# Experts 4 to 7 of a macaron block: their w1 is shifted by GpSimd instead of TensorE, and two gate rows are fetched ahead of the last weights

## The chip, the cores and the metric

The kernel runs on one Trainium2 chip, on all 8 cores. Each core computes one of the 8 sequences; nothing is exchanged between cores. The metric is the device time of the slowest core in microseconds (us). A profile is one execution, recorded on its slowest core (core 0 here).

## The reference

For each sequence `x` of 512 tokens by 128 features, in float32:

```
x = x + 0.5 * ffn(layernorm(x))
x = x + attention(layernorm(x))
x = x + 0.5 * ffn(layernorm(x))

ffn(x):   probs = softmax(x @ gate_w.T + gate_b)        # 8 experts, the best two are kept
          h = relu(x @ w1[e] + b1[e])                   # 128 -> 512
          y = h @ w2[e] + b2[e]                         # 512 -> 128
          out = sum over e of gate[e] * y
```

All 8 experts are computed for all tokens; a gate of zero drops the other six.

## The kernel before, in words

**Two-part numbers.** A float32 product is made of three faster matmuls: each operand is split into a rounded part (`hi`) and the rest (`lo`), and hi*hi, hi*lo and lo*hi are summed in PSUM. So every weight has to be split before its first use. ScalarE (ACT) rounds it (`round_part`, L646), and VectorE (DVE, for w1, `split_part`, L1299) or GpSimd (POOL, for w2, L516) subtracts. A part has a number n: 2e is w1 of expert e, 2e+1 is w2 of expert e.

**The shifted w1.** The kernel's features sum to zero over the 128 inputs (layer norm), so only 127 of them are carried, and the row of the last is used for a constant 1 that brings the bias. For that, the last row of w1 is subtracted from the other 127. Before the change TensorE (PE) does it for all experts: `project_weights` (L914) multiplies the loaded w1, in `stage`, by the constant matrix `less_last`, into a free PSUM bank, in plain float32. ACT and DVE then read the shifted w1 from PSUM.

**Units.** Each of the two FFNs is a loop over 32 units; a unit is half of an expert for half of the tokens, or a quarter of an expert for all of them. Every engine has its own program with the same loop, and its order inside a unit is written out by hand. In unit u PE runs the first matmuls of block u (`mm1`, L796, L797, L801), then small jobs (`misc`), then the second matmuls of block u-3 (`mm2`, L775 to L777; `LAG` is 3). ACT rounds block u (`hh`, L594), DVE subtracts (`hl`, L1152). Three PSUM banks hold the results of `mm1`, so `mm1` of block u waits until `hl` of block u-3 is made. In the first FFN experts 4, 5, 6 and 7 come first in units 16, 18, 20 and 22.

**Tables of units.** `PROJECT_UNIT` says in which unit PE shifts w1 of an expert, `HI_UNIT` in which unit ACT rounds a part (ahead of `hh` of that unit) and, for w1, DVE subtracts (behind `hl`), `POOL_LO` in which unit POOL subtracts for w2. POOL also adds gated expert outputs (`add_gated`, L524), each after DVE has made them (`gate_y`, L1176).

**Loads.** One queue, that of SyncE (SP), issues nearly all transfers, in program order: `load_part` (L408 for w1, L410 for w2, 256 KB each), the attention's weights (L452 to L455), and then `gate_rows`. This stores the gates to DRAM (L423), waits for the store, and fetches one gate row for each block that needs it, copied to all partitions (L429), each behind a wait that its buffer is free. `row_loaded` tells DVE that the row is there.

Of the kernel before, what the change touches and what calls it, by code (L numbers as in the profile page):

```python
# [36 lines left out]
P = 128  # L37
# [122 lines left out]
Z_BANK = [z_bank(v) for v in range(2 * UNITS)]  # L160

SCALE_UNITS, JOIN_UNITS, ROUND_UNITS, LO_UNITS = (8, 9, 10, 11, 12, 14, 15), (18, 20, 21), (20, 22, 23), (24, 25)
PROJECT_UNIT = {1: 1, 2: 2, 3: 5, 4: 9, 5: 11, 6: 13, 7: 15}
HI_UNIT = {1: 1, 2: 2, 3: 4, 4: 3, 5: 7, 6: 6, 7: 9, 8: 10, 9: 11, 10: 12, 11: 13, 12: 14, 13: 15, 14: 16, 15: 17}
POOL_LO = {1: 1, 3: 4, 5: 7, 7: 9, 9: 12, 11: 14, 13: 16, 15: 18}


def need(eng, sem, count):
# [14 lines left out]
def macaron(nc, x_d, gamma_d, wq_d, wkv_d, wo_d, gw_d, gb_d, w1_d, b1_d, w2_d, b2_d, out_d):  # L183
    with ExitStack() as ctx:
# [77 lines left out]
        kvs = place("stage", HG, FF).rearrange("p (k f) -> p k f", k=HG)  # L262


        numA, denA = (place("stage", HEADS, NP, DH).rearrange("p (h a e) -> p h a e", h=HEADS, a=NP) for _ in range(2))
        numB, denB = (place("stage", HG, NQ, DH).rearrange("p (k j e) -> p k j e", k=HG, j=NQ) for _ in range(2))
        den, rden, onT = (place("stage", TH) for _ in range(3))
# [37 lines left out]
            ("gam_ready", "attn_scaled", "wu_zeroed", "wu_joined", "wk_step", "attn_rounded", "wkv_ready", "wu_ready"))  # L305
        z_done, h_hi, h_lo = sem("z_done"), sem("h_hi"), sem("h_lo")
        less_last_ready, b1_col_zeroed, b1_col_ready = sem("less_last_ready"), sem("b1_col_zeroed"), sem("b1_col_ready")
        w_projected = [sem(f"w_projected{e}") for e in range(E)]
        gwb_loaded, gb_loaded = sem("gwb_loaded"), sem("gb_loaded")
        b2_loaded, ones_set, b1_full, b1_hi, b1_lo, b1_placed, gw_shifted = (  # L310
            sem(n) for n in ("b2_loaded", "ones_set", "b1_full", "b1_hi", "b1_lo", "b1_placed", "gw_shifted"))
# [51 lines left out]
            return z_banks[Z_BANK[v]]  # L363

        def projected(e):
            return (Q_bank, y[:, 1, :], N[:, :], Q_bank, M[:, :], Q_bank, M[:, :], Q_bank)[e]

        def sum_of(i):
            return Q_tok if i == 2 * NH - 1 else M_tok

        def source_of(n):
            return projected(parts[n][1]) if parts[n][0] == 1 else stage[:, n, :]

        def tokens(q):

# [24 lines left out]
        def _(sp):  # L400
# [3 lines left out]
            def load_part(n):  # L404
                assert n > 0
                w, e = parts[n]
                if w == 1:
                    sp.dma_start(stage[:, n, :], w1_d[e, :, :]).then_inc(w_loaded[n], 16)  # L408
                else:
                    sp.dma_start(stage[:, n, :].rearrange("p (k d) -> p k d", k=KC),  # L410
                                 w2_d[e, :, :].rearrange("(k p) d -> p k d", p=P)).then_inc(w_loaded[n], 16)
# [4 lines left out]
                sp.dma_start((w1h, w1l)[n][P - 1:P, COLUMN_EXPERTS:E, :].rearrange("o e (k p) -> o (e k) p", k=KC).bitcast(F32),  # L416
                             b1r[COLUMN_EXPERTS * KC:E * KC, n, :].bitcast(F32)).then_inc(b1_placed, 16)

            def gate_rows(r):

                t = slice(ROUTES[r][1] * P, ROUTES[r][2] * P)
                sp.wait_ge(gT_plain, r + 1)
                sp.dma_start(gates_dr[:, t], gTp[QUAD:QUAD + E, t]).then_inc(gates_stored[r], 16)  # L423
                sp.wait_ge(gates_stored[r], 16)
                for q in range(ROWS_FROM[r], ROWS_FROM[r + 1]):
                    if q not in SELECTED:
                        e = ORDER[q][1]
                        need(sp, gy_done, q - ROW_RING + 1)
                        sp.dma_start(gate[:, q % ROW_RING, 0:width(q)],  # L429
                                     gates_dr[e:e + 1, tokens(q)].to_broadcast([P, width(q)])  # L430
                                     ).then_inc(row_loaded[q % ROW_RING], 16)
# [21 lines left out]
            sp.dma_start(wq[:, :, :], wq_d.rearrange("p (h i) -> p h i", h=HEADS)).then_inc(attn_loaded, 16)  # L453
            sp.dma_start(wkv[:, :], wkv_d).then_inc(attn_loaded, 16)
            sp.dma_start(wo[:, :], wo_d).then_inc(wo_loaded, 16)  # L455
            for e in (5, 6, 7):
                load_part(2 * e)
                load_part(2 * e + 1)
            gate_rows(0)
            gate_rows(1)  # L460
            gate_rows(2)
            store(0)
            store(1)
            sp.wait_ge(stored, 16 * NH)
# [2 lines left out]
        def _(pool):  # L467
# [45 lines left out]
            def split_part(n):  # L513
# [2 lines left out]
                pool.tensor_tensor(part_lo[n][rows], stage[rows, n, :], part_hi[n][rows].bitcast(F32),  # L516
                                   ALU.subtract).then_inc(w_lo[n], 1)

            def add_gated(q):
                if not added(q):  # L520
                    return
                pool.wait_ge(gy_done, q + 1)
                need(pool, acc_done, adds_before(q))
                pool.tensor_tensor(acc[:, tokens(q)], acc[:, tokens(q)], gy[:, q % 2, 0:width(q)],  # L524
                                   ALU.add).then_inc(acc_done, 1)
# [28 lines left out]
            def ffn(f):  # L554
                for u in range(UNITS + LAG + 2):
                    if f == FFN1:
                        for n in range(PARTS):
                            if POOL_LO.get(n) == u:
                                split_part(n)
                        if u == 3:  # L560
                            constants()
                        if u in JOIN_UNITS:
                            join_weights(JOIN_UNITS.index(u))
                        if u in LO_UNITS:
                            attention_lo(LO_UNITS.index(u))
                        if u == 29:
                            inverse_deviation(LN_ATTN)
                    elif u == 6:
                        inverse_deviation(LN2 + 1)
                    for q in range(len(ORDER)):  # L570
                        if ffn_of(q) == f and gate_unit(q) == u:
                            add_gated(q)
                    if f == FFN1 and u == 27:
                        for n in range(PARTS):
                            pool.wait_ge(w_lo[n], 1)
                        pool.memset(phk[:, :, :, FA + FB_ONE + 1:FF], 0.0).then_inc(attn_cst, 1)
                        pool.memset(numA, 0.0).then_inc(attn_cst, 1)
                        pool.memset(denA, 0.0).then_inc(attn_cst, 1)
# [11 lines left out]
        def _(act):  # L590
# [48 lines left out]

            def round_part(n):  # L640
                rows = rows_of(n)
                if parts[n][0] == 1:
                    act.wait_ge(w_projected[parts[n][1]], 1)
                else:
                    act.wait_ge(w_loaded[n], 16)
                act.activation(part_hi[n][rows], source_of(n)[rows, :], ACT.Copy).then_inc(w_hi[n], 1)  # L646
# [126 lines left out]
        def _(pe):  # L773
# [125 lines left out]
            def project_weights(e):  # L899
# [3 lines left out]
                elif e == 2:  # L903
                    pe.wait_ge(xT_lo, LN1 + 2)
                elif e == 3:
                    pe.wait_ge(w_lo[0], 1)
                elif e == 4:
                    pe.wait_ge(gT_plain, 1)
                elif e == 5:
                    pe.wait_ge(row_ready, 1)  # L910
                elif e > 5:
                    pe.wait_ge(w_lo[2 * (e - 2)], 1)
                pe.wait_ge(w_loaded[2 * e], 16)
                mm = pe.matmul(projected(e), less_last[:, :], stage[:, 2 * e, :], start=True, stop=(e >= COLUMN_EXPERTS))  # L914
                if e == 0:
# [2 lines left out]
                if e < COLUMN_EXPERTS:  # L918
                    for k in range(KC):
                        mm = pe.matmul(projected(e)[:, k * P:(k + 1) * P], b1_col[:, e, k, :], ident[:, :],  # L920
                                       start=False, stop=(k == KC - 1))
                mm.then_inc(w_projected[e], 1)

            def gate_rows(i):

# [15 lines left out]
            def centre_weights():  # L941
# [1 line left out]
                pe.wait_ge(wk_step, 2)  # L943
                pe.wait_ge(attn_scaled, 3)
                pe.wait_ge(centre_ready, 1)
                pe.wait_ge(w_lo[2 * (E - 2)], 1)
                pe.matmul(M[:, 0:KVW], centre[:, :], wkv_f, start=True, stop=True).then_inc(wkv_centred, 1)

            def keys_values(g):
# [2 lines left out]
                                                  (xTh, xTl, (raw_hi, 1), (raw_lo, 1)))  # L952
                if g == 0:
                    pe.wait_ge(wkv_ready, 1)
                    pe.wait_ge(w_lo[2 * (E - 1)], 1)
                else:
                    pe.wait_ge(v_copied, HC)
                tok = [slice(g * TH + c * P, g * TH + c * P + P) for c in range(HC)]
# [96 lines left out]

            def misc(f, u):
                if f == FFN1:
                    for e in range(1, E):
                        if PROJECT_UNIT[e] == u:
                            project_weights(e)  # L1060
                for i, q in enumerate(PAIRS):
# [457 lines left out]
```

## Time and profile before

| | us |
|---|---|
| median of 3 runs | 146.63 (146.49 to 146.76) |
| the profiled execution | 146.29 |
| its span, first to last instruction, slowest core | 144.2 |
| spans of the 8 cores | 143.4 to 144.2 |
| busy in the span: PE | 137.7 (95%) |
| busy in the span: DVE | 100.6 (70%) |
| busy in the span: ACT | 69.9 (49%) |
| busy in the span: POOL | 47.8 (33%) |

The time of an execution is a little more than the span, as it holds the start and the end of the program. Times in the rows below count from the first instruction. A row of the timeline gives start, duration, engine, line, operation, output and inputs; matmuls are pipelined, so the distance between starts says more than the duration of one. Busy shares are means over stages with different limits, and the granted clock of TensorE is given as a share of full speed.

### The profile page before, as it was taken

The numbers are of one execution on the slowest core, as the hardware profiler recorded it, in microseconds if no ns is written. First come the engines' busy times: TensorE is split into PE (matmuls) and PEld (weight loads), VectorE is DVE, ScalarE is ACT, GpSimd is POOL, SyncE is SP. The second block draws the span as 40 slices with busy tenths as digits, with TensorE's granted clock in tenths as the row PEclk, the third lists the DMA queues.
The fourth block names the chain that finished last, engine by engine and source line by source line (L and its number), as shares of the span: only waits on it lengthen the run. The fifth ranks groups of instructions, "written<-read, shape, count | busy, mean of one in ns | idle before, by whom it ended". The sixth has DMA issues, their size and how long they took to land.

```text
span 144.2 us, 2865 instructions; the slowest of 8 cores (143.4 to 144.2 us)
## 1 busy us (share of the span) xinstructions
PE 137.7 (95%) x1038; PEld 117.5 (81%) x1038; DVE 100.6 (70%) x256; ACT 69.9 (49%) x141; POOL 47.8 (33%) x73
## 2 busy tenths in 40 slices
PE   6999999999999999998899999999799999999992
PEld 6687977777789999987778678689799998788991
DVE  2649996575876866976794655997599747557482
ACT  3146648776764654353665164163434544343410
POOL 7507223346296394349340010001222014032130
DMA  3569897282010251230000000005000056300102
GB/s 110 108 180 232 211 293 198 29 170 60 0 41 9 36 62 41 41 36 0 0 5 0 0 5 2 5 2 57 16 5 0 5 88 106 102 15 22 36 0 73
DMA packets 10119, 8.65 MB, mean 60 GB/s; under 512 B 1458, under 2 KB 8306, under 8 KB 10106
## 3 DMA queue, kind: packets, MB, share of 16 engines
q1 hardware_dynamic: 9962, 8.22, 25.9%
q10 hardware_dynamic: 144, 0.26, 0.5%
q8 instruction: 8, 0.13, 0.4%
q14 instruction: 5, 0.04, 0.1%
HBM read 8.16 MB, written 0.29 MB: 59 GB/s over the span
## 4 chain that ended last, share of the span: by engine, by line
PE 72%; issue 16%; DVE 5%; POOL 4%; ACT 1%; POOLq 0%; DVEq 0%
PE z L796 6%; PE y L776 5%; PE y L777 5%; PE y L775 5%; PE z L801 5%; PE z L797 5%; PE N L775 3%; PE Q L914 3%; PE N L776 3%; PE N L777 3%; PE y L1101 3%; PE DEN L801 2%; PE DEN L796 2%; PE DEN L797 2%; PE N L991 2%
## 5 line engine op out<-in xcount | busy, mean ns | idle before, releaser
L594 ACT ACTIVATE hh<-z 128x512 fp32r<-128x512 f32 x46 | 27.6, 599 | 34.3 <-PE z L801 34.0
L1152 DVE SCALAR_TENSOR_TENSOR hl<-z,hh 128x512 fp32r<-128x512 f32 x46 | 31.5, 687 | 16.9 <-ACT hh L594 16.3
L524 POOL TENSOR_TENSOR acc<-acc,gy 128x256 f32<-128x256 f32 (+1 forms) x18 | 16.6, 924 | 40.0 <-DVE gy L1176 40.0
L775 PE MATMUL y<-hh,w2h 128*128 128x256 f32 (+1 forms) x72 | 24.2, 336 | 0.0
L796 PE MATMUL z<-xTh,w1h 128*128 128x256 f32 (+1 forms) x76 | 22.4, 313 | 0.3 <-DVE w1l L1299 0.3
L776 PE MATMUL y<-hl,w2h 128*128 128x256 f32 (+1 forms) x72 | 21.9, 304 | 0.0
L777 PE MATMUL y<-hh,w2l 128*128 128x256 f32 (+1 forms) x72 | 21.9, 304 | 0.0
L797 PE MATMUL z<-xTh,w1l 128*128 128x256 f32 (+1 forms) x76 | 21.6, 303 | 0.0
L801 PE MATMUL z<-xTl,w1h 128*128 128x256 f32 (+1 forms) x76 | 18.1, 303 | 0.0
L1152 DVE SCALAR_TENSOR_TENSOR hl<-DEN,hh 128x512 fp32r<-128x512 f32 x18 | 12.4, 690 | 7.8 <-ACT hh L594 7.6
L594 ACT ACTIVATE hh<-DEN 128x512 fp32r<-128x512 f32 x18 | 10.8, 600 | 11.0 <-PE DEN L801 10.8
L516 POOL TENSOR_TENSOR w2l<-stage,w2h 128x512 fp32r<-128x512 f32 x8 | 10.3, 1295 | 16.7 <-ACT w2h L646 16.7
L796 PEld LDWEIGHTS z<-xTh,w1h 128*128 128x128 f32 x76 | 14.3, 188 | 1.9 <-issue 0.6
L470 POOL TENSOR_TENSOR rstd<-var,mhalf 128x2 f32<-128x2 f32 x6 | 4.2, 700 | 33.1 <-DVE var L1206 27.1
L775 PEld LDWEIGHTS y<-hh,w2h 128*128 128x128 f32 x72 | 13.5, 188 | 1.9 <-issue 0.7
L776 PEld LDWEIGHTS y<-hl,w2h 128*128 128x128 f32 x72 | 13.6, 189 | 1.7 <-issue 1.2
L797 PEld LDWEIGHTS z<-xTh,w1l 128*128 128x128 f32 x76 | 14.3, 188 | 0.7
L777 PEld LDWEIGHTS y<-hh,w2l 128*128 128x128 f32 x72 | 13.6, 188 | 0.7
L801 PEld LDWEIGHTS z<-xTl,w1h 128*128 128x128 f32 x76 | 12.1, 188 | 0.7
L775 PE MATMUL N<-hh,w2h 128*128 128x256 f32 (+1 forms) x32 | 10.8, 339 | 0.0
L776 PE MATMUL N<-hl,w2h 128*128 128x256 f32 (+1 forms) x32 | 9.8, 308 | 0.0
L777 PE MATMUL N<-hh,w2l 128*128 128x256 f32 (+1 forms) x32 | 9.8, 307 | 0.0
(233 smaller groups left out, 283.2 us busy)
## 6 DMA issues: line engine op xcount, KB each, us to landing
stage<-in_w SPq DMA_DIRECT2D x15, 256.0 KB, 6.7
gate<-gates_dr SPq DMA_DIRECT2D x14, 128.0 KB, 4.5
gate<-gates_dr SPq DMA_DIRECT2D x6, 256.0 KB, 5.5
stage<-in_w ACTq DMA_DIRECT2D x1, 256.0 KB, 3.4
x<-in_x SPq DMA_DIRECT2D x2, 128.0 KB, 3.0
out<-x SPq DMA_DIRECT2D x2, 128.0 KB, 1.7
phq<-in_wkv SPq DMA_DIRECT2D x1, 128.0 KB, 6.6
phq<-in_wq SPq DMA_DIRECT2D x1, 64.0 KB, 6.1
```

The lines of the kernel that those rows point to most:

```text
L516: pool.tensor_tensor(part_lo[n][rows], stage[rows, n, :], part_hi[n][rows].bitcast(F32), ALU.subtract).then_inc(w_lo[n], 1)
L524: pool.tensor_tensor(acc[:, tokens(q)], acc[:, tokens(q)], gy[:, q % 2, 0:width(q)], ALU.add).then_inc(acc_done, 1)
L594: act.activation(hh[:, v % RING, :], z_of(v), ACT.Relu).then_inc(h_hi, 1)
L775: pe.matmul(out, a_hi, b_hi, start=start, stop=False)
L776: pe.matmul(out, a_hi, b_lo, start=False, stop=False)
L777: return pe.matmul(out, a_lo, b_hi, start=False, stop=stop)
L796: pe.matmul(out[:, cc * w:(cc + 1) * w], w1h[:, e, col], x_hi, start=(cc == 0), stop=False)
L797: pe.matmul(out[:, cc * w:(cc + 1) * w], w1l[:, e, col], x_hi, start=False, stop=False)
L801: mm = pe.matmul(out[:, cc * w:(cc + 1) * w], w1h[:, e, col], x_lo, start=False, stop=(cc == len(cols) - 1))
L914: mm = pe.matmul(projected(e), less_last[:, :], stage[:, 2 * e, :], start=True, stop=(e >= COLUMN_EXPERTS))
L1101: pe.matmul(y[:, 0, 0:P], filler[:, :], filler[:, :], start=True, stop=True)
L1152: dve.scalar_tensor_tensor(hl[:, v % RING, :], z_of(v), 0.0, hh[:, v % RING, :].bitcast(F32), ALU.max, ALU.subtract).then_inc(h_lo, 1)
```

## The change

For experts 4 to 7 PE's `project_weights` is gone. SP loads, behind w1 of each of them, its last row again, copied to all partitions (`wrow`, 256 KB written). POOL's new `shift_weights` subtracts this from the first 127 rows of `stage`, in place. ACT's `round_part` waits for that (`w_shifted`), and ACT and DVE now read w1 of these experts from `stage`, in SBUF. In SP's program the loads of experts 6 and 7 have moved behind the first store of gates and the first two gate rows (of blocks 2 and 3). The unit tables change for the last parts. Waits on PE that kept PSUM banks apart are replaced where the bank's last user is another one.

```
-PROJECT_UNIT = {1: 1, 2: 2, 3: 5, 4: 9, 5: 11, 6: 13, 7: 15}
-HI_UNIT = {1: 1, 2: 2, 3: 4, 4: 3, 5: 7, 6: 6, 7: 9, 8: 10, 9: 11, 10: 12, 11: 13, 12: 14, 13: 15, 14: 16, 15: 17}
-POOL_LO = {1: 1, 3: 4, 5: 7, 7: 9, 9: 12, 11: 14, 13: 16, 15: 18}
+PROJECT_UNIT = {1: 1, 2: 2, 3: 5}
+SHIFTED_FROM = 4
+SHIFT_UNIT = {4: 9, 5: 11, 6: 13, 7: 16}
+HI_UNIT = {1: 1, 2: 2, 3: 4, 4: 3, 5: 7, 6: 6, 7: 9, 8: 10, 9: 11, 10: 12, 11: 13, 12: 14, 13: 16, 14: 18, 15: 19}
+POOL_LO = {1: 1, 3: 4, 5: 7, 7: 9, 9: 12, 11: 14, 13: 17, 15: 20}
...
+        wrow = place("phq", E - SHIFTED_FROM, H).rearrange("p (e k) -> p e k", e=E - SHIFTED_FROM)
...
         def source_of(n):
-            return projected(parts[n][1]) if parts[n][0] == 1 else stage[:, n, :]
+            return projected(parts[n][1]) if parts[n][0] == 1 and parts[n][1] < SHIFTED_FROM else stage[:, n, :]
...
                     sp.dma_start(stage[:, n, :], w1_d[e, :, :]).then_inc(w_loaded[n], 16)
+                    if e >= SHIFTED_FROM:
+                        sp.dma_start(wrow[:, e - SHIFTED_FROM, :], w1_d[e, P - 1:P, :].to_broadcast([P, H])
+                                     ).then_inc(row_spread[e], 16)
...
-            for e in (5, 6, 7):
-                load_part(2 * e)
-                load_part(2 * e + 1)
-            gate_rows(0)
-            gate_rows(1)
-            gate_rows(2)
+            load_part(2 * 5)
+            load_part(2 * 5 + 1)
+            store_gates(0)
+            gate_rows(ROWS_FROM[0], 4)
+            load_part(2 * 6)
+            load_part(2 * 6 + 1)
+            load_part(2 * 7)
+            load_part(2 * 7 + 1)
+            gate_rows(4, ROWS_FROM[1])
+            store_gates(1)
+            gate_rows(ROWS_FROM[1], ROWS_FROM[2])
+            store_gates(2)
+            gate_rows(ROWS_FROM[2], ROWS_FROM[3])
...
+            def shift_weights(e):
+
+                pool.wait_ge(w_loaded[2 * e], 16)
+                pool.wait_ge(row_spread[e], 16)
+                pool.tensor_tensor(stage[0:P - 1, 2 * e, :], stage[0:P - 1, 2 * e, :], wrow[0:P - 1, e - SHIFTED_FROM, :],
+                                   ALU.subtract).then_inc(w_shifted, 1)
...
                 for u in range(UNITS + LAG + 2):
                     if f == FFN1:
+                        for e in range(SHIFTED_FROM, E):
+                            if SHIFT_UNIT[e] == u:
+                                shift_weights(e)
...
-                if parts[n][0] == 1:
-                    act.wait_ge(w_projected[parts[n][1]], 1)
+                if parts[n][0] == 1 and parts[n][1] >= SHIFTED_FROM:
+                    act.wait_ge(w_shifted, parts[n][1] - SHIFTED_FROM + 1)
+                elif parts[n][0] == 1:
+                    act.wait_ge(w_projected, parts[n][1] + 1)
```

Three places show how the order moves. `stage` holds the loaded weights, `phq` is the tile in which `wrow` lies, and the line numbers of the changed kernel are its own.

On PE, in the first FFN, unit 9 and the end of unit 8: before,

```order
L775 MATMUL N<-hh,w2h 128x512
L776 MATMUL N<-hl,w2h 128x512
L777 MATMUL N<-hh,w2l 128x512
L796 MATMUL z<-xTh,w1h 128x512
L797 MATMUL z<-xTh,w1l 128x512
L801 MATMUL z<-xTl,w1h 128x512
L914 MATMUL M<-stage,less_last 128x512
L775 MATMUL N<-hh,w2h 128x512
```

and in the changed kernel

```order
L804 MATMUL N<-hh,w2h 128x512
L805 MATMUL N<-hl,w2h 128x512
L806 MATMUL N<-hh,w2l 128x512
L825 MATMUL z<-xTh,w1h 128x512
L826 MATMUL z<-xTh,w1l 128x512
L830 MATMUL z<-xTl,w1h 128x512
L804 MATMUL N<-hh,w2h 128x512
```

The shift between `mm1` and `mm2` is gone; the same happens in units 11, 13 and 15.

On POOL, from unit 9 of the first FFN: before,

```order
L516 TENSOR_TENSOR w2l<-stage,w2h 128x512 [waits w_hi7]
L516 TENSOR_TENSOR w2l<-stage,w2h 128x512 [waits w_hi9]
L524 TENSOR_TENSOR acc<-acc,gy 128x512 [waits gy_done]
L516 TENSOR_TENSOR w2l<-stage,w2h 128x512 [waits w_hi11]
L524 TENSOR_TENSOR acc<-acc,gy 128x512 [waits acc_done,gy_done]
```

and in the changed kernel

```order
L540 TENSOR_TENSOR stage<-stage,phq 127x512 [waits row_spread4,w_loaded8]
L533 TENSOR_TENSOR w2l<-stage,w2h 128x512 [waits w_hi7]
L540 TENSOR_TENSOR stage<-stage,phq 127x512 [waits row_spread5,w_loaded10]
L533 TENSOR_TENSOR w2l<-stage,w2h 128x512 [waits w_hi9]
L548 TENSOR_TENSOR acc<-acc,gy 128x512 [waits gy_done]
L540 TENSOR_TENSOR stage<-stage,phq 127x512 [waits row_spread6,w_loaded12]
L533 TENSOR_TENSOR w2l<-stage,w2h 128x512 [waits w_hi11]
L548 TENSOR_TENSOR acc<-acc,gy 128x512 [waits acc_done,gy_done]
L540 TENSOR_TENSOR stage<-stage,phq 127x512 [waits row_spread7,w_loaded14]
```

Each shift waits for two loads; that of expert 6 stands behind the first `add_gated`.

On SP, from the last load of expert 5 on, in the changed kernel:

```order
L417 DMA stage<-in_w 128x4x128
L430 DMA gates_dr<-gTp 8x512 [waits gT_plain]
L439 DMA gate<-gates_dr 128x512 [waits gates_stored0]
L439 DMA gate<-gates_dr 128x512 [waits gy_done]
L412 DMA stage<-in_w 128x512
L414 DMA phq<-in_w 128x512
L417 DMA stage<-in_w 128x4x128
L412 DMA stage<-in_w 128x512
L414 DMA phq<-in_w 128x512
L417 DMA stage<-in_w 128x4x128
L439 DMA gate<-gates_dr 128x512 [waits gy_done]
```

Before, the four loads of experts 6 and 7 stood ahead of the store of the gates, with no wait, and the third gate row stood right behind the second.

## Rows read from the trace of the kernel before

**Rows 1.** Windows: length, busy us (x) of PE, PEld, DVE, ACT, POOL, PEclk, DMA share, GB/s.

```profile
24.00:38.78 14.78, 14.78 (x56) 10.27 (x55) 8.91 (x16) 11.77 (x25) 5.15 (x4) 1.00 0.34 69
38.78:56.00 17.22, 17.22 (x139) 16.44 (x138) 12.61 (x23) 9.46 (x17) 13.34 (x15) 1.00 0.21 35
100.50:102.00 1.50, 0.60 (x5) 0.40 (x5) 1.28 (x4) 0.60 (x1) 0.65 (x1) 1.00 0.37 96
```

**Rows 2.** Timeline of PE, 26 to 41 us (start, duration, engine, line, operation).

```profile
26.26 1.02 PE L914 MATMUL M<-stage,less_last 128*128 128x512 f32 x2
...
27.35 0.39 PE L776 MATMUL N<-hl,w2h 128*128 128x512 f32 x1
27.57 0.40 PE L777 MATMUL N<-hh,w2l 128*128 128x512 f32 x1
...
29.21 0.39 PE L796 MATMUL DEN<-xTh,w1h 128*128 128x512 f32 x1
...
40.16 0.28 PE L796 MATMUL DEN<-xTh,w1h 128*128 128x256 f32 x1
```

**Rows 3.** Timeline of POOL at 32 us.

```profile
32.17 1.29 POOL L524 TENSOR_TENSOR acc<-acc,gy 128x512 f32<-128x512 f32 x1 [0.69 <-DVE gy L1176]
```

**Rows 4.** Timeline of ACT, a weight's rounding and the next `hh`; then one `hh`.

```profile
10.99 0.63 ACT L646 ACTIVATE w2h<-stage 128x512 fp32r<-128x512 f32 x1
11.51 0.60 ACT L594 ACTIVATE hh<-z 128x512 fp32r<-128x512 f32 x1
...
30.11 0.60 ACT L594 ACTIVATE hh<-DEN 128x512 fp32r<-128x512 f32 x1
```

**Rows 5.** Timeline of DVE, units 11, 14 and 15.

```profile
30.74 0.69 DVE L1152 SCALAR_TENSOR_TENSOR hl<-DEN,hh 128x512 fp32r<-128x512 f32 x1
31.35 0.74 DVE L1176 SCALAR_TENSOR_TENSOR gy<-N,b2c,gate 128x512 f32<-128x512 f32 x1
...
37.27 0.22 DVE L1413 TENSOR_SCALAR centre<-ident 128x128 f32<-128x128 f32 x1
...
38.66 0.68 DVE L1152 SCALAR_TENSOR_TENSOR hl<-z,hh 128x512 fp32r<-128x512 f32 x1
```

**Rows 6.** Timeline of SP's queue: issues of loads, store and gate rows.

```profile
15.19 0.43 SPq L410 DMA_DIRECT2D stage<-in_w  x1
...
19.36 0.44 SPq L410 DMA_DIRECT2D stage<-in_w  x1
24.30 0.30 SPq L423 DMA_DIRECT2D gates_dr<-gTp  x1
25.78 0.34 SPq L429 DMA_DIRECT2D gate<-gates_dr  x1
26.18 0.41 SPq L429 DMA_DIRECT2D gate<-gates_dr  x1
26.63 0.43 SPq L429 DMA_DIRECT2D gate<-gates_dr  x1
```

**Rows 7.** DMA issues at 15.19, 19.36, 25.78, 26.18, 26.63: KB, us to landing.

```profile
stage<-in_w SPq DMA_DIRECT2D x1, 256.0 KB, 8.0
stage<-in_w SPq DMA_DIRECT2D x1, 256.0 KB, 6.7
gate<-gates_dr SPq DMA_DIRECT2D x1, 256.0 KB, 4.9
gate<-gates_dr SPq DMA_DIRECT2D x1, 256.0 KB, 6.5
gate<-gates_dr SPq DMA_DIRECT2D x1, 256.0 KB, 6.7
```

**Rows 8.** The same on core 5, its third gate row, issued at 26.04.

```profile
gate<-gates_dr SPq DMA_DIRECT2D x1, 256.0 KB, 5.5
```

**Rows 9.** Timeline of DVE and POOL, 66 to 71 us.

```profile
66.60 1.91 DVE L1323 SCALAR_TENSOR_TENSOR stage<-kv 128x128 f32<-128x128 f32 x1
...
70.43 0.29 DVE L1323 SCALAR_TENSOR_TENSOR stage<-kv 128x128 f32<-128x128 f32 x1
...
66.49 1.88 POOL L552 TENSOR_TENSOR stage<-kv 128x896 f32<-128x896 f32 x1
```

More of the change, by code:

```diff
@@ L307, in macaron @@
         less_last_ready, b1_col_zeroed, b1_col_ready = sem("less_last_ready"), sem("b1_col_zeroed"), sem("b1_col_ready")
-        w_projected = [sem(f"w_projected{e}") for e in range(E)]
+        w_projected = sem("w_projected")
+        row_spread, w_shifted = {e: sem(f"row_spread{e}") for e in range(SHIFTED_FROM, E)}, sem("w_shifted")
         gwb_loaded, gb_loaded = sem("gwb_loaded"), sem("gb_loaded")
@@ L365, in projected @@
         def projected(e):
-            return (Q_bank, y[:, 1, :], N[:, :], Q_bank, M[:, :], Q_bank, M[:, :], Q_bank)[e]
+            return (Q_bank, y[:, 1, :], N[:, :], Q_bank)[e]
         def sum_of(i):
@@ L417, in place_bias, with store_gates @@
                              b1r[COLUMN_EXPERTS * KC:E * KC, n, :].bitcast(F32)).then_inc(b1_placed, 16)
-            def gate_rows(r):
+            def store_gates(r):
                 t = slice(ROUTES[r][1] * P, ROUTES[r][2] * P)
@@ L424, in gate_rows @@
                 sp.wait_ge(gates_stored[r], 16)
-                for q in range(ROWS_FROM[r], ROWS_FROM[r + 1]):
+            def gate_rows(first, end):
+                for q in range(first, end):
                     if q not in SELECTED:
@@ L906, in project_weights @@
                     pe.wait_ge(w_lo[0], 1)
[L907 to L912, printed above, removed]
                 pe.wait_ge(w_loaded[2 * e], 16)
@@ L921, in project_weights @@
                                        start=False, stop=(k == KC - 1))
-                mm.then_inc(w_projected[e], 1)
+                mm.then_inc(w_projected, 1)
             def gate_rows(i):
@@ L945, in centre_weights @@
                 pe.wait_ge(centre_ready, 1)
-                pe.wait_ge(w_lo[2 * (E - 2)], 1)
+                pe.wait_ge(gT_plain, 1)
                 pe.matmul(M[:, 0:KVW], centre[:, :], wkv_f, start=True, stop=True).then_inc(wkv_centred, 1)
@@ L954, in keys_values @@
                     pe.wait_ge(wkv_ready, 1)
-                    pe.wait_ge(w_lo[2 * (E - 1)], 1)
+                    pe.wait_ge(row_ready, 1)
                 else:
@@ L1057, in misc @@
                 if f == FFN1:
-                    for e in range(1, E):
+                    for e in range(1, SHIFTED_FROM):
                         if PROJECT_UNIT[e] == u:
```

## The prediction, made before the changed kernel was run

> **What bounds the kernel now.** I read the windows first, then PE's timeline, then the rows of the engines and the queue that would have to feed PE in the changed stage. In the stretch of 24 to 38.78 us, units 9 to 15, PE is busy for all of its 14.78 us, at a granted clock of 1.00, the level of 2.4 GHz, while POOL works for 5.15 us and the DMA engines for about a third [rows 1]. So here every PE instruction that goes is worth its full length, and POOL has room. The same row says what can undo it: ACT is busy for 11.77 of 14.78 us, and its program makes `hh` for PE behind whatever it waits for.
>
> Of the transfers I read issue and landing [rows 6, 7]. The last load of expert 7 is issued at 19.36 and lands at 26.06, long before its use in unit 22. The store of gates goes out at 24.30, the first gate row at 25.78.
>
> **What is removed.** One shift on PE lasts from the start of L914 at 26.26 to the next product; the second matmul behind it, L776, starts at 27.35, 1.09 us later, where one matmul takes 27.57 - 27.35 = 0.23 [rows 2]. So a shift costs 1.09 - 0.23 = 0.86 us. There are four, in units 9, 11, 13 and 15, all in a stretch without a gap: **-3.4 us**. The weight loads beside them overlap matmuls and count for nothing.
>
> **What is added and hidden.** POOL does four subtractions of 127x512. The nearest row, 128x512 with both inputs in SBUF, is 1.29 us [rows 3]: 5.2 us more on an engine with about 9.6 us free in that stretch, so the work itself costs nothing. ACT rounds w1 from SBUF instead of PSUM, which its w2 rows do already (0.63) [rows 4]. SP issues four more transfers of 256 KB at about 0.45 us of its time each [rows 6]. The two in front of the store (experts 4 and 5) go out with the loads around 15 us and SP then waits for the gates until 24.30 anyway. The new waits of PE on `gT_plain` and `row_ready` are for things done some 10 us earlier: nothing. The shifts of experts 4 and 5 find their data: even with two more transfers ahead, the last load of expert 5, which lands at 15.19 + 8.0 = 23.2 now [rows 6, 7], comes by 27.2 (below), while ACT rounds w1 of expert 5 only behind `hh` of block 11, at 30.11 - 0.86 + 0.5 = 29.8 [rows 4], so that its shift may start as late as 28.5. Expert 7 is rounded in unit 18, four units behind expert 6, with POOL's own queue ahead of it and not the load. The third gate row, now behind the weights, is used some 10 us after it lands. I cost these at nothing.
>
> **What is late next: expert 6.** SP reaches its loads only behind the wait for the gates and the first two gate rows. So w1 of expert 6 takes the place of the third gate row, issued at 26.63, which lands 6.7 us later, at 33.3 [rows 6, 7]. Its copied row is the transfer behind it. The trace has no copy of a weight's row; the nearest are the gate rows, also one row of 2 KB copied to 128 partitions. They land at 30.68, 32.68 and 33.33, so one more costs between 0.65 and 2.0 us. I take the mean, 1.3, as all three come from one burst: the copied row lands at **34.6** (33.9 to 35.3). POOL could start sooner: the first `add_gated` ahead of the shift needs the gate row that lands at 30.7 and `gate_y` (0.74, [rows 5]), and ends at about 31.5 + 1.29 = 32.8. So the load decides.
>
> Behind POOL waits ACT: it rounds this part in unit 14 ahead of `hh` of block 14. From the start of the shift to `hl` of block 14: shift 1.29 [rows 3], rounding 11.51 - 10.99 = 0.52 [rows 4], `hh` to `hl` 30.74 - 30.11 = 0.63 [rows 4, 5], `hl` 0.69 [rows 5], together 3.1 us. PE needs it for `mm1` of block 17, which starts at 40.16 now [rows 2] and at 36.7 once 3.4 us are gone. So the shift has to start by 33.6; a start at 34.6 makes PE wait 1.0 us. Then DVE is behind: after `hl` of block 14 stand the small L1413, the w1 subtraction and `gate_y`, 38.66 - 37.27 = 1.39 us as these three run now [rows 5], and `hl` of block 15, 2.7 us in all counted from the start of `hl` 14, where PE comes to `mm1` of block 18 after 0.69 and one unit of six matmuls, 1.40, 2.1 us: another 0.6. From there each later block has two us of room again: `mm1` of block 11 starts at 29.21 [rows 2] and its `hl` ends at 31.35 + 0.08 = 31.43 [rows 5], 2.2 us, of the 4.2 that three units take.
>
> **The sum.** -3.4 + 1.0 + 0.6 = **-1.8 us**. The first FFN's end moves by that, and all that follows hangs on it. Against the profiled execution's 146.29 this gives 144.5. That execution is 0.34 below the median of the runs, 146.63, so the forecast is **144.8**. With the ends of the copied row it is 144.1 (33.9) to 145.5 (35.3). That PE stands still for a us has no price of its own: in the last stretch it is busy for 0.60 of 1.50 us and the clock stays at 1.00 [rows 1].
>
> **A lock between DVE and POOL.** The subtraction L1323, two inputs from SBUF, took 0.29 us alone and 1.91 at 66.60, when it ended just behind a POOL instruction that ran from 66.49 to 68.37 [rows 9]: it stood still for that instruction. The change turns DVE's four w1 subtractions into this kind, `stage` and `w1h`, while before one input came from PSUM. The Trainium skill, "SBUF — State Buffer", section "SBUF: two separate sides", has it as a rule: VectorE and GpSimd share a pair of ports, and a VectorE operation with two SBUF inputs and a GpSimd operation shut each other out for a whole instruction. By that rule four meetings would be four stops on DVE. The rows agree with it, and in the sum I still take 0: a stop lasts at most 1.29 us, which the 2.0 us of room in a block cover, except in units 14 and 15, where the room is gone; and there POOL ends its next w2 subtraction 2.6 us after the shift's start, DVE comes to its own 3.1 or more after it, and POOL's next instruction waits for DVE's `gate_y`. Were they to meet, it would be +1.3.
>
> **The rivals.**
>
> *The copies come early, full saving.* On core 5 the third gate row is issued at 26.04 and lands after 5.5 us, at 31.5 [rows 8], 1.8 before core 0. A queue that quick brings the copied row of expert 6 by 33.5, POOL starts when its own queue lets it, and PE never waits: 146.63 - 3.4 = **143.2**. For it: between 23 and 27 us the queue has less ahead of it than now. Against it: the time is that of the slowest core, and core 0's rows are its measure.
>
> *The copies are slow, slower than before.* Every copy of one row takes 2.0 us, the dear end. The two copies in front of the store add up to 4.0 us to the queue: the last load of expert 5 lands at 27.2 instead of 23.2. Now the load that lands at 26.06 does not hold the store, so it would be held by up to 1.1 us, and all behind it. With w1 of expert 6 2.0 behind the second gate row (32.7) as well and its copied row 2.0 behind that, the shift starts at 37.8: the wait of PE is 4.2 + 0.6, the sum +1.4, and the time 148.0. The point from which this decides is a start at 36.4, where 3.4 us are eaten; a start at 37.2 gives **147.4**. For it: the one pair of rows 2.0 apart. Against it: the next pair is 0.65 apart, and weights come 0.7 apart ((26.06 - 23.2) over four loads).
>
> *The lock decides.* DVE and POOL meet in units 14 to 18 and the sum loses another 1.3: **146.1**. For it: L1323. Against it: the order above.
>
> *The gain doesn't reach the end.* Something behind the first FFN, such as POOL's additions, which now have 5.2 us of other work ahead, sets its end: **146.6**. Against it: up to 56 us PE is still busy without a gap, for 17.22 us of 17.22, while POOL has 3.9 us to spare there on top of the 9.6 before [rows 1].
>
> **How the numbers follow.** A measurement of this kernel can tell about 0.2%, 0.3 us, from no change. The forecast's case gets 0.50 (its own range 144.0 to 145.6), the early copies 0.20, the slow ones 0.13, the lock 0.10, no effect 0.07. Faster by over 0.2%: the first two and nearly all of the lock's, 0.78. Slower: 0.13, less the edge, 0.12. The rest, 0.10, is within 0.2%. For 8 in 10 the range goes from the full saving, 143.2, to the middle part of the slow case, 147.2; outside it lie the dear end of the slow case and a few cases below the full saving.
>
> **What would show it.** Right: in the changed profile PE has no shift in units 9, 11, 13 and 15; the shift of expert 6 starts on POOL at 34 to 35 us, released by a DMA and not by POOL's own queue; ACT stands ahead of the rounding in unit 14; PE has a gap of about 1 us ahead of the first matmul of block 17 and a smaller one a unit later, and none elsewhere in the first FFN. Wrong: no gap and a shift at about 32.8 (early copies); a gap of over 3 us (slow copies), with the store's landing later than 25.8; a w1 subtraction on DVE longer than 1 us beside a POOL instruction, with a gap on PE behind it (the lock); a stage after the first FFN that is longer by what this one is shorter (no effect). What would make the prediction wrong most easily is the landing of one transfer, the copied row of expert 6: each us there is one us of the time.

## The result: slower, and by the slowest of eight unequal cores

The changed kernel takes **149.54 us** (median, 148.39 to 150.51), the kernel before 146.56 us beside it (146.32 to 146.76). The ratio is 1.018 (95% interval 1.0125 to 1.0238). The forecast was 144.8, in a range of 143.2 to 147.2, so direction and range are both wrong. Which core is the slowest changes from one execution to the next (0, 4, 5 or 6), but in all five that were recorded it is one with a lowered clock, 0.977 or 0.988. The ratios here leave out executions over 1.5% above the fastest of the same kernel, or with one half of the chip over 1% longer at a lower clock.

The profiled execution of the change took 149.14 us. Its page gives the span, the chain that ended last by engine, and that chain by line:

```profile
span 147.0 us, 2858 instructions; the slowest of 8 cores (140.5 to 147.0 us)
...
PE 61%; issue 17%; DMA 7%; DVE 6%; POOL 5%; ACT 2%; SPq 0%; POOLq 0%; ACTq 0%; DVEq 0%
DMA phq<-in_w 7%; PE z L825 5%; PE y L804 5%; PE y L805 4%; PE y L806 4%; PE z L830 4%; PE z L826 4%; PE N L804 3%; PE y L1124 3%; PE DEN L825 2%; PE N L805 2%; PE N L806 2%; PE DEN L830 2%; PE DEN L826 2%; PE N L1014 2%
```

The costliest entry of the chain is the copied row, `phq<-in_w`, with 7% of 147 us. The cores' spans and granted clocks:

```profile
core 1: 144.1 us, clock 0.999
core 2: 140.5 us, clock 1.000
...
core 5: 147.0 us, clock 0.977
core 6: 140.7 us, clock 1.000
```

Before, the eight stood between 143.4 and 144.2. Now cores 0, 2 and 6 have a saving (0 takes 141.5), and core 5 has lost 3.4 us against its 143.6. I read core 5 first: windows, with the columns of [rows 1].

```profile
24.00:35.90 11.90, 11.88 (x54) 9.36 (x53) 7.29 (x11) 7.39 (x16) 5.46 (x4) 1.00 0.77 130
35.90:39.59 3.69, 0.00 (x0) 0.00 (x1) 0.74 (x3) 1.89 (x5) 2.49 (x2) 0.89 0.99 230
39.00:45.00 6.00, 5.41 (x18) 4.39 (x18) 4.84 (x11) 3.81 (x9) 3.99 (x4) 0.50 0.22 77
```

PE stands still for 3.7 us, and then works at a granted clock of 0.50, the level of 1.2 GHz, until about 45.5 us. The DMA landings of core 5, of the transfers issued at 24.81 (first gate row), 25.66 (w1 of expert 6) and 26.13 (its copied row), with us to landing:

```profile
gate<-gates_dr SPq DMA_DIRECT2D x1, 256.0 KB, 3.5
...
stage<-in_w SPq DMA_DIRECT2D x1, 256.0 KB, 5.3
...
phq<-in_w SPq DMA_DIRECT2D x1, 256.0 KB, 10.1
```

The weight lands at 31.0, the copied row at 36.3, 5.3 us behind it. The timelines of POOL, ACT, DVE and PE on core 5 (in brackets the idle time ahead and what ended it):

```profile
30.28 1.30 POOL L548 TENSOR_TENSOR acc<-acc,gy 128x512 f32<-128x512 f32 x1 [0.39 <-DVE gy L1199]
36.40 1.26 POOL L540 TENSOR_TENSOR stage<-stage,phq 127x512 f32<-127x512 f32 x1 [4.82 <-DMA phq<-in_w]
```
```profile
37.70 0.63 ACT L675 ACTIVATE w1h<-stage 127x512 fp32r<-127x512 f32 x1 [6.08 <-POOL stage L540]
38.23 0.58 ACT L621 ACTIVATE hh<-DEN 128x512 fp32r<-128x512 f32 x1
```
```profile
30.86 1.27 DVE L1322 TENSOR_TENSOR w1l<-stage,w1h 127x512 fp32r<-127x512 f32 x1
...
38.84 0.69 DVE L1175 SCALAR_TENSOR_TENSOR hl<-DEN,hh 128x512 fp32r<-128x512 f32 x1 [6.12 <-ACT hh L621]
```
```profile
35.48 0.40 PE L806 MATMUL y<-hh,w2l 128*128 128x512 f32 x1
39.59 0.58 PE L825 MATMUL DEN<-xTh,w1h 128*128 128x256 f32 x1 [3.71 <-DVE hl L1175]
```

This is the predicted chain link for link: POOL's shift waits for the copied row, ACT's rounding for the shift, `hh` stands behind the rounding, `hl` behind `hh`, and the first matmul of block 17 behind `hl`. From the shift's start to that matmul it is 39.59 - 36.40 = 3.19 us; 3.1 was forecast. What was not forecast is 36.40.

The account of core 5, by PE's starts against the trace of before: four shifts gone, -3.4; PE was 0.2 us ahead already before unit 9; the gap, +3.9 (counted from start to start: 39.59 - 35.48 = 4.1, where one matmul takes 0.2); units 17 and 18 and the product of `centre` at 1.2 GHz, +2.9 (6.92 us from 39.59 to 46.51, before 4.01). The last `mm1` of the unit behind them came at 43.35 and comes at 46.51, 3.2 later, which is -3.4 - 0.2 + 3.9 + 2.9. Then +0.6 from a slower step of PE (last section). Together +3.8 at the last `mm1` of the first FFN (60.13 before, 63.91 now); 0.4 comes back before the end.

On cores 1, 3, 4 and 7 something else is late. Core 1, its first gate row (issued at 26.07), then DVE and POOL:

```profile
gate<-gates_dr SPq DMA_DIRECT2D x1, 256.0 KB, 6.7
```
```profile
32.87 0.75 DVE L1199 SCALAR_TENSOR_TENSOR gy<-N,b2c,gate 128x512 f32<-128x512 f32 x1 [2.07 <-DMA gate<-gates_dr]
```
```profile
33.70 1.28 POOL L548 TENSOR_TENSOR acc<-acc,gy 128x512 f32<-128x512 f32 x1 [2.54 <-DVE gy L1199]
35.45 1.27 POOL L540 TENSOR_TENSOR stage<-stage,phq 127x512 f32<-127x512 f32 x1 [0.47 <-DMA phq<-in_w]
```

The first gate row, which I had left at its old landing, comes at 32.8, and holds `gate_y` with `hl` behind it on DVE, and POOL's addition with the shift behind it. On cores 1, 4 and 7 the shift then waits another 0.5 to 1.2 us for the copied row. On cores 1, 3, 4 and 7 the gate row takes 6.5 to 7.0 us from issue to landing; before it took 4.8 to 5.3 on all eight. On cores 0, 2, 5 and 6 it takes 3.5 to 3.8. On cores 0, 2 and 6 the copied row lands 0.7 us behind its weight and PE has no gap over 0.3 us in these units: there the rival of the early copies came true.

So there are two late transfers: a **copied row** far behind its weight on one core, and a **first gate row** that is late on four.

### The profile page after: what moved, and what is told of

The parts are those of the page before. It is cut to its first block, busy times and chain, and to the rows that moved or that the text cites. A ratio compares the mean times of both kernels' runs of the same rounds, so it can differ in the third digit from the quotient of the medians.

```text
span 147.0 us, 2858 instructions; the slowest of 8 cores (140.5 to 147.0 us)
## 1 busy us (share of the span) xinstructions
PE 137.0 (93%) x1030; PEld 118.3 (80%) x1030; DVE 100.9 (69%) x256; ACT 69.3 (47%) x141; POOL 52.9 (36%) x77
## 4 chain that ended last, share of the span: by engine, by line
PE 61%; issue 17%; DMA 7%; DVE 6%; POOL 5%; ACT 2%; SPq 0%; POOLq 0%; ACTq 0%; DVEq 0%
DMA phq<-in_w 7%; PE z L825 5%; PE y L804 5%; PE y L805 4%; PE y L806 4%; PE z L830 4%; PE z L826 4%; PE N L804 3%; PE y L1124 3%; PE DEN L825 2%; PE N L805 2%; PE N L806 2%; PE DEN L830 2%; PE DEN L826 2%; PE N L1014 2%
## 5 line engine op out<-in xcount | busy, mean ns | idle before, releaser
L825 PE MATMUL DEN<-xTh,w1h 128*128 128x256 f32 (+1 forms) x28 | 8.9, 332 | 3.7 <-DVE hl L1175 3.7
```

What stands on the lines that cost most here:

```text
L825: pe.matmul(out[:, cc * w:(cc + 1) * w], w1h[:, e, col], x_hi, start=(cc == 0), stop=False)
```

## The experiments

Ratios are to the kernel before, run on the same chip beside them.

**e1_distinct.** The extra transfer of the same size reads 128 different rows; what POOL subtracts is then not the last row.

```
-  sp.dma_start(wrow[..], w1_d[e, P-1:P, :].to_broadcast([P, H]))
+  sp.dma_start(wrow[..], w1_d[e, :, :])
```

> The changed kernel, but the four extra transfers read the 128 different rows of w1 instead of its last row 128 times: same bytes, same place in the queue. The output is not the reference's, as experts 4 to 7 then work with a w1 of zeros. Theory A (the reads of one row are what is late and varies from core to core): the extra transfer of expert 6 lands within 1 us of its w1 on every core, 31 to 33.5 us; the gap of PE ahead of block 17 is under 0.5 us everywhere, all spans are 140 to 141.5, the time is 143 to 144. Theory B (the place behind the gates is what is late, the kind of read does not matter): the landing stays at 32 to 36 depending on the core, the time 148 to 150. Theory C (POOL's shift and its lock with DVE is what costs): 148 to 150, with the gap behind long w1 subtractions.

146.38 us, ratio 1.001 (0.998 to 1.003). That is between the first theory's 143 to 144 and the others' 148 to 150. All 16 extra transfers for experts 6 and 7 land 0.6 to 1.2 us behind their weight. The very late ones are gone, and 2.6 us with them (1.018 against 1.001). The first gate row still takes 6.5 to 7.3 us on six cores, and PE's gaps of 0.3 to 0.7 us stay. So the very late copied row goes with the kind of read; why the gate row is late isn't told apart by this run.

**e2_order_back.** All weights and copied rows in front of the store, as the weights stood before.

```
-  load 5; store_gates(0); two gate rows; load 6, 7; gate row
+  load 5, 6, 7; store_gates(0); three gate rows
```

> The changed kernel with SP's order of before: all loads of experts 5 to 7, with their copied rows, ahead of the store of gates. Theory A: the copied rows are still slow but have 5 us or more in hand; that of expert 6 lands before 30 us, its shift waits for POOL's own queue and not for a DMA. The first gate row now comes behind four copies, by 2 to 4 us later (32 to 34 on the slowest core), which can hold gate_y of block 2 and so POOL's first addition; the time is 143.5 to 146. Theory B: 143.2 to 144.5, the same without the gate rows' delay. Theory C: 148 to 150, as POOL does the same work.

Median of five 155.34 us; ratio 1.020 (1.018 to 1.022), by the two lowest, 149.4 each. No theory had this: the time is that of the third, and the cause isn't. On core 0 the store is issued at 24.59, the first gate row only at 31.23: the store lands behind the queue's loads, now lengthened by the copied rows. `gate_y` waits 4.48 us for that row, and PE's gap moves to block 16 (2.35 us).

**e3_late_round.** The two shifts, roundings and subtractions of experts 6 and 7 some units later (shifts in 16 and 18, w1 rounded in 17 and 20).

> The changed kernel with later units: the shifts of experts 6 and 7 in units 16 and 18, their w1 rounded in 17 and 20, their w2 in 18 and 21, POOL's subtractions in 19 and 22. SP's order is unchanged, so the copied row of expert 6 lands as before at 32 to 36. Theory A: ACT reaches the rounding 4.2 us later (about 37.5 us), so the same landings cost nothing or under 1 us on the worst core; no gap ahead of block 17, the granted clock stays at 1.00 on all cores, the time is 143.2 to 144.5. Theory B: the same. Theory C: 147 or more, as the lock and POOL's work remain, now closer to the first use of expert 6.

146.21 us, ratio 0.997 (0.996 to 0.999); 143.2 to 144.5 was expected. The wait ahead of block 17 is gone, but w1 of expert 7 is now split just ahead of its use, and what is gained is lost there. On core 2 its copied row had landed at 34.9, and PE waits for the split all the same (DVE, then PE):

```profile
43.92 1.23 DVE L1322 TENSOR_TENSOR w1l<-stage,w1h 127x512 fp32r<-127x512 f32 x1
45.20 0.38 PE L825 MATMUL z<-xTh,w1h 128*128 128x256 f32 x1 [1.13 <-DVE w1l L1322]
```

So here it is the place of the split, and not a transfer, that costs. On core 0 the copied row of expert 6 comes 4.0 us behind its weight, and PE waits another 1.1 us for the split of expert 6: room of a unit or two doesn't cover that either.

**e4_order_only.** The kernel before with the new order of SP's queue and no copied rows; PE does all shifts.

> The kernel before with the new order of SP alone: loads of experts 6 and 7 behind the store and the first two gate rows, PE still makes all shifts, no copied rows. Theory A: w1 of expert 6 lands at 31 to 33, PE's shift in unit 13 runs at 33.6, so at most 0.5 us is lost: 146.3 to 147.1. Theory B (the place behind the gates is what is late): w1 of expert 6 lands at 34 to 36 on some core and holds PE's own shift, time 148 to 150.

147.44 us, ratio 1.006 (1.004 to 1.008). The order alone costs 0.9 us, more than the first theory's 0.5 and less than the second's. The first gate row lands after 6.1 to 7.2 us on four cores, and w1 of expert 6, two transfers behind it, holds PE's own shift for 0.8, 0.2 and 0.7 us on three of them (2, 4 and 7).

**e5_no_copy** and **e6_no_copy_order_back.** No copied rows (POOL subtracts zeros); e5 in the new order, e6 in the old one.

```
-  sp.dma_start(wrow[..], w1_d[e, P-1:P, :].to_broadcast([P, H]))
+  pool.memset(wrow, 0.0)
```

> The changed kernel without the four extra transfers: POOL sets the tile to zero once and subtracts zeros, so the output is not the reference's (w1 of experts 4 to 7 is not shifted). SP's order is the new one. Theory A, as the first four runs leave it (the extra transfers are what is late, both in their own landing and in what they hold up in the queue): the first gate row lands by 31, w1 of expert 6 at 31 to 34, its shift starts at 33 to 34.5, the gap of PE is 0 to 1.5 us, the time 143.3 to 145. Theory B (the place behind the gates): what is left over 143.2 is its price, 0.9 as in the run of the order alone: 144.1. Theory C (POOL's shift and its lock with DVE): 147 or more.

> The same, with SP's order of before as well: no extra transfers, all weights ahead of the gates. Theory A and B: no shift waits for a DMA, PE has no gap ahead of blocks 16 to 18, the full four shifts are saved: 143.0 to 143.5. Theory C: 145 or more, with gaps of PE behind w1 subtractions of DVE that last over 1 us.

e5: 146.52 us, ratio 0.998 (0.995 to 1.001). e6: **143.78 us, ratio 0.979 (0.974 to 0.985)**. POOL's work, ACT's longer list and the SBUF reads are the same in both and in the change. So POOL carries the shifts, PE's saving reaches the end, and everything that is lost hangs on the transfers. With POOL's shifts in place the new order costs 2.7 us (e5 against e6), not only the 0.9 of e4, and the copied rows add 3.0 (the change against e5). The first theory's time for e5, 143.3 to 145, and its gate row by 31 were missed. On core 3 of e5 the shift waits for no transfer of its own; the addition ahead of it is late:

```profile
33.66 1.28 POOL L546 TENSOR_TENSOR acc<-acc,gy 128x512 f32<-128x512 f32 x1 [2.56 <-DVE gy L1197]
34.91 1.72 POOL L538 TENSOR_TENSOR stage<-stage,phq 127x512 f32<-127x512 f32 x1
```

On core 0 of e6 the shift starts at 32.14, POOL and DVE meet, and PE doesn't notice (POOL, then DVE):

```profile
32.14 1.75 POOL L534 TENSOR_TENSOR stage<-stage,phq 127x512 f32<-127x512 f32 x1
```
```profile
31.47 1.27 DVE L1316 TENSOR_TENSOR w1l<-stage,w1h 127x512 fp32r<-127x512 f32 x1
```

**e7_copies_unused.** e4 with the four copied rows fetched and not used.

> The kernel before with SP's new order and the four extra transfers, which nothing uses: PE makes all shifts. Against the run of the order alone (147.4) it shows what the extra transfers do to the rest of the queue. Theory A: the first gate row lands 1 to 2 us later, w1 of expert 6 too, PE's shift of expert 6 waits 1 to 3 us for it: 148 to 150. If the extra transfers hurt only by their own landing, it stays at 147.0 to 147.8.

Median of five 150.12 us; ratio 1.020 (1.011 to 1.029), by the three lowest. Against e4, the mere fetching of the rows costs some 2 us. The gate row isn't 1 to 2 us later, as was expected (6.5 to 7.2 us on six cores), but on core 6 PE's shift of expert 7 waits 2.1 us for w1, which is queued behind the copied row of expert 6.

**f1_wait_rows.** e5, and SP waits for both gate rows before it issues the loads of experts 6 and 7.

```
   two gate rows
+  sp.wait_ge(row_loaded[..], ..)      # both
   load 6, 7
```

> As e5_no_copy (no copied rows; w1 of experts 4 to 7 is not shifted, POOL subtracts zeros; order of the change), and SP waits until both gate rows have landed before it issues the loads of experts 6 and 7. If what stands behind the gate rows in the queue is what makes them late, they land 4.0 to 5.3 us after issue on every core, at 28.0 to 30.5, where e5 had 32.2 to 33.0 on its slow cores; the loads of expert 6 then go out only at 28 to 30.5 and land 3 to 6 us later, at 32 to 36, so the shift waits for its load instead and the time is little better or worse, 145.5 to 147.5. If the gate rows are late because of the time or the other cores' traffic, and not because of this queue, they stay at 32 or later on four or more cores.

145.36 us (145.5 to 147.5 was expected), ratio 0.989 (0.987 to 0.992), better than e5 although the weights go out later (w1 of expert 6 by 4.6 us on core 3). Core 3: SP's issues, then the landing of the first gate row (issued at 26.09), then POOL.

```profile
26.09 0.81 SPq L436 DMA_DIRECT2D gate<-gates_dr  x2
31.46 0.33 SPq L412 DMA_DIRECT2D stage<-in_w  x1
```
```profile
gate<-gates_dr SPq DMA_DIRECT2D x1, 256.0 KB, 4.6
```
```profile
31.64 1.30 POOL L549 TENSOR_TENSOR acc<-acc,gy 128x512 f32<-128x512 f32 x1 [0.46 <-DVE gy L1200]
34.73 1.29 POOL L541 TENSOR_TENSOR stage<-stage,phq 127x512 f32<-127x512 f32 x1 [1.80 <-DMA stage<-in_w]
```

On the same core of e5 the gate row took 6.7 us. Over all cores it takes 3.7 to 5.5 us here, 3.1 to 4.6 in e6 and 4.8 to 5.3 before; in the kernels with at least four loads issued behind it (the change, e1, e4, e5, e7) it took more than 5.8 us on 25 of 40 cores. That is the cause of the late gate row: **what is issued behind it**. Whether it is the transfers in its own queue or those of the other cores isn't shown, as f1 holds both back. The own queue alone doesn't decide it: in e4 and e5, with the same transfers behind it, the row takes 3.5 to 4.1 us on six cores and 5.7 to 7.2 on ten. On three cores it landed at 30.7 to 31.1, a little later than I expected. The shift now waits for its load, as expected.

**g1_wait_copy.** The change, and SP waits for the copied row of expert 6 before it issues anything behind it.

> The change, and SP waits until the copied row of expert 6 has landed before it issues w2 of expert 6 and all behind it. If transfers behind a copied row are what makes it and the gate rows late, the copied row lands within 2.0 us of w1 of expert 6 on every core, the first gate row 4 to 5.5 us after its issue, and the shift of expert 6 starts at 32 to 34.8: PE's gap ahead of block 17 is at most 1 us and the time is 144.0 to 145.8. If one-row reads are slow in themselves on some cores (all of them read the same row), the copied row still lands 3 us or more behind w1 on one or two cores, the gap there is 2 us or more, and the time stays at 146.5 to 150.

Median 152.33 us, ratio 1.038 (1.028 to 1.049): the worst, and above the 150 of the second theory. My theory that what follows in the queue also makes the copied row late **fell**. Core 2: the landings of w1 of expert 6 (issued at 27.25) and of its copied row (27.73), then SP, PE and the windows with PE's clock.

```profile
stage<-in_w SPq DMA_DIRECT2D x1, 256.0 KB, 5.6
...
phq<-in_w SPq DMA_DIRECT2D x1, 256.0 KB, 9.2
```
```profile
27.73 0.43 SPq L414 DMA_DIRECT2D phq<-in_w  x1
36.94 0.38 SPq L417 DMA_DIRECT2D stage<-in_w  x1
```
```profile
40.24 0.58 PE L826 MATMUL DEN<-xTh,w1h 128*128 128x256 f32 x1 [4.13 <-DVE hl L1176]
```
```profile
40.00:46.00 6.00, 5.76 (x18) 4.62 (x19) 4.31 (x10) 2.13 (x5) 1.28 (x1) 0.50 0.87 104
```

Nothing is issued behind the copied row for 9 us, and it is still 4.1 us behind its weight; that of expert 7 is 4.6 behind on this core. The gap of 4.1 us is again followed by a clock of 0.50.

**g2_wait_copy_late.** g1 with the roundings of e3.

> As g1_wait_copy, with the later rounding of e3_late_round (shifts in units 16 and 18, w1 of experts 6 and 7 rounded in units 17 and 20). If the transfers behind are the cause, no wait is left in units 14 to 18, the later loads (expert 7's and its copied row, issued at 32 to 35) land by 41, and the time is 143.6 to 144.8, better than the versions so far. If the late issue costs more than it gives, PE waits behind expert 7's copied row ahead of units 20 to 22, as in e3_late_round, and the time is 145.5 or more.

Median 149.35 us, ratio 1.015 (1.005 to 1.025). PE waits 0.9 to 3.5 us for the split of w1 of expert 7, as the second theory says, but not everywhere for its copied row: on core 1 that had landed 5.8 us ahead of the split, and it is the place of the split again, as in e3.

Two versions ask whether the gain can be had with the real rows.

**b1_two_late.** Only experts 6 and 7 are shifted on POOL; weights in the old order; the two copied rows directly behind the first two gate rows; w1 rounded in units 17 and 19.

```
+  load 5, 6, 7; store_gates(0); two gate rows; copied rows of 6 and 7; gate row
+SHIFT_UNIT = {6: 15, 7: 17}
```

> A version meant to keep a part of the gain: only experts 6 and 7 are shifted by POOL, SP's order of the weights is that of before, the two copied rows stand behind the first two gate rows, and w1 of experts 6 and 7 is rounded in units 17 and 19. Two shifts of PE saved: 1.7 us. Theory A: the copies land at 33 to 37 and are needed at about 38 and 41: 144.8. If one-row reads behind gate rows can land at 39 or later, as in the changed kernel on its slowest core, 145.5 to 147. Theory C: 146.5 or more.

**144.89 us, ratio 0.989 (0.982 to 0.996)**: it beats both kernels. The copied rows land at 30.4 to 35.3 and nobody waits for them. On core 0, where that of expert 7 comes last, at 35.3, POOL starts its shift 4.6 us later, straight behind other work:

```profile
39.93 1.27 POOL L537 TENSOR_TENSOR stage<-stage,phq 127x512 f32<-127x512 f32 x1
```

Two shifts of 0.86 us are 1.7; measured 1.6.

**b3_four_late.** b1 with all four experts; the copied rows of experts 4 and 5 go with their weights, in front of the store.

> All four experts' w1 shifted on POOL, as in the change, but the loads of experts 6 and 7 in front of the store as before, the copied rows of experts 4 and 5 behind their loads, those of 6 and 7 behind the two gate rows, and the rounding of expert 6's and 7's w1 in units 17 and 19. If only transfers behind the gate rows and a late copied row of expert 6 cost time: the gate rows have two behind them as in b1_two_late, nothing waits, and the saving is that of e6_no_copy_order_back, 143.5 to 144.2. If copied rows in front slow the queue (e2_order_back), the loads of experts 6 and 7 and the gate rows behind the two copies of 4 and 5 come later, the first gate row at 31.5 to 33 on some cores, and the time is 145 to 147.

Median 148.37 us, ratio 1.010 (1.005 to 1.016): the second theory in kind, with a time above its 145 to 147. SP on core 0:

```profile
22.18 0.44 SPq L420 DMA_DIRECT2D stage<-in_w  x1
24.04 0.30 SPq L433 DMA_DIRECT2D gates_dr<-gTp  x1
29.38 0.81 SPq L442 DMA_DIRECT2D gate<-gates_dr  x2
```

The last load lands only at 29.2, 3.1 us later than before, the store behind it is done at 29.4, and all gate rows follow.

## Why the prediction was wrong, step by step

- *What is removed, -3.4.* Right as a term: in e6 the first matmul of block 17 starts at 36.33 on core 0, 3.83 before the 40.16 of [rows 2], of which 0.43 stood before unit 9 and is gone again after unit 18. At the end 2.7 are left; 0.65 goes to PE's slower step (below).
- *What is added and hidden.* POOL's 5.2 us, ACT's reads and the shifts of experts 4 and 5 cost nothing that shows: e6 has them all. Here the store wasn't held: the first gate row goes out 1.5 or 1.6 us behind it on all cores, before 1.5 to 2.0, and the rival of the slow copies failed on that point, though b3 and e2 show that the mechanism is real once more stands in front.
- *The first gate row lands at 30.7 as before.* **Failed.** I moved four loads and two copied rows behind it and priced only what they suffer from it, never what it suffers from them: it lands at 28.1 to 32.8 in the change. The new order costs 0.9 us alone (e4) and 2.7 with POOL's shifts (e5 against e6). POOL's addition, forecast to end at 32.8, ends at 34.2 to 35.0 on four cores. On core 3 it alone decides when the shift starts; on 1, 4 and 7 the copied row still does, as forecast.
- *The copied row costs 0.65 to 2.0 us, 34.6 with ends 33.9 and 35.3.* **Failed**. In the change it lands at 31.9 to 36.3, and the copied rows cost 3.0 us (against e5). The ends were spacings of three rows of one core [rows 6, 7]. Of the 16 copied rows of experts 6 and 7 in the profiled change 14 are 0.6 to 1.3 us behind their weight, one 1.9, one 5.3. With e7 and g1, 8 of 48 are over 2.0. A mean was the wrong measure where the slowest of eight cores sets the time: one such row on one core is enough.
- *Core 0's rows are its measure.* Failed for the same reason; I had it as the argument against the early copies.
- *The chain of 3.1 us.* Right: 3.19. Its due time too: core 5's `mm1` of block 17 began some 0.8 us ahead of core 0's, so the shift was due at about 32.8; 36.40 is 3.6 late, and the gap is 3.71.
- *+0.6 at block 18.* 0.4 on the cores of e5 that wait; hidden on core 5.
- *That PE stands still has no price of its own.* **Failed.** I took it from a stretch in which PE was busy for 0.60 of 1.50 us. After 3.7 and 4.1 us without work the clock was at 1.2 GHz for the next 6 us; on core 5 that is 2.9 us, on top of 3.9 for the gap. Where the gaps were 0.3 to 1.5 us (cores 1, 3, 4, 7) it stayed at 1.00. In between the runs differ: in b3 it was at 0.50 behind a gap of 1.9 us (core 0), in g2 at 1.00 behind one of 2.6 (core 2). By the prediction's own sum a shift that is 3.6 late gives 147.4 (-3.4 + 3.6 + 0.6), just past the end of the range. So the late row alone would have missed it by little, and the clock, put at nothing, takes it out by 2 us more.
- *The lock.* It happens, at about half of the 1.3 us that I gave it: in e6 DVE's subtraction takes 1.27 for 0.68 us and POOL's shift 1.75 for 1.29 [rows 3]. The Trainium skill, "SBUF — State Buffer", section "SBUF: two separate sides", has a VectorE operation with two SBUF inputs and a GpSimd operation shut each other out, and these rows agree. In e6 it costs PE nothing. Where the gate row is late, the room is gone, and the 0 in the sum is too low: on core 3 of e5 the subtraction takes 1.40 beside POOL's addition, the shift 1.72, and PE's first gap ends with the `hl` right behind that subtraction (DVE, then PE):

```profile
34.10 1.40 DVE L1320 TENSOR_TENSOR w1l<-stage,w1h 127x512 fp32r<-127x512 f32 x1
35.42 0.68 DVE L1173 SCALAR_TENSOR_TENSOR hl<-z,hh 128x512 fp32r<-128x512 f32 x1
36.24 0.35 PE L823 MATMUL z<-xTh,w1h 128*128 128x256 f32 x1 [0.34 <-DVE hl L1173]
```

  From the shift's 1.72 for 1.29 I estimate some 0.4 of the 1.0 us that PE has waited there by block 17.

Of the rivals, the slow copies had the side and the place, but not the way: not every copy dear, but one far out, with the clock on top.

What stays open is why a copied row is 4 to 5 us late on some cores. The transfer isn't waiting beside idle DMA engines. Between 31.0 and 36.2 those of core 5 are busy for 0.87 of the time, but move only 117 GB/s; on core 2, where no copied row is late, it is 0.95 and 307 (core 5, then core 2):

```profile
31.00:36.20 5.20, 4.88 (x24) 3.72 (x23) 1.73 (x2) 0.60 (x1) 0.58 (x1) 1.00 0.87 117
31.00:35.00 4.00, 4.00 (x22) 3.32 (x21) 2.02 (x3) 2.02 (x6) 3.19 (x3) 1.00 0.95 307
```

That it goes with the reading of one row for all partitions is what e1 shows (0 of 16 so late, and 2.6 us less); how that read becomes slow, and why on some cores only, isn't shown. Smaller delays come without it: in f1, with no copied rows, w1 of expert 7 lands 2.8 and 3.1 us behind the transfer ahead of it on cores 2 and 4. That in g1 the late ones are on cores 2 and 3, next to each other, is no pattern: in e7 they are on 3 and 6.

## What to carry to other kernels

Price a transfer by its worst landing over all cores and several executions, not by a mean of three rows of one core, and ask of every transfer that is moved which ones it now stands behind: they can come later too. Put work that hangs on a fetch with such a spread several units ahead of its use, or give it to fewer parts (b1 moves half of the shifts, and none of them is waited for). And price a stall of the matmul engine with the clock that follows it.

## What was not expected of the hardware

- The landing of a transfer depends on what is issued *after* it: one gate row takes 3.7 to 5.5 us when SP holds the loads back (f1), and over 5.8 us on 25 of 40 cores with four or more loads behind it, in kernels where all eight cores do the same.
- PE's step takes one of two lengths at a granted clock of 1.00. In units of twelve matmuls of 256 columns the distance from unit to unit is 1.36 us on all cores of before, e4, e7, b1 and b3, and 1.41 on all cores of e6 (and on five of the change), unit after unit. PE's timeline in e6, core 0:

```profile
46.43 0.40 PE L824 MATMUL DEN<-xTl,w1h 128*128 128x256 f32 x2
...
47.84 0.40 PE L824 MATMUL z<-xTl,w1h 128*128 128x256 f32 x2
```

Over thirteen units that is 0.65 us, the part of the 3.4 that e6 doesn't bring to the end. What chooses between them wasn't found; a PE without the four shifts isn't enough, as b3 has 1.36.
